# Second scores three steps behind the first, both given alternately to four row strips, and the maxima turned in the result bank's free half

## Chip, cores and metric
One core of one Trainium2 chip. The metric is the device time of one execution in microseconds, median of the runs.

## What is computed
Four layers over x of 4 x 256 x 128 (float32). Each layer is a gated cross-attention and a gated mixture of experts:

```
x = x + tanh(g_xattn[l]) * attention_l(layernorm(x), ctx)     # 16 heads of 8, softmax over 256 keys
x = x + tanh(g_ffn[l])   * experts_l(layernorm(x))            # 8 experts, top 2 (layer 3: top 1)
```
Attention masks: given masks in layers 0 and 1, a band of +-4 keys in layer 2, a distance decay in layer 3. Experts: ReLU with 512 hidden units (0 and 3), GELU with 512 (1), SwiGLU with 128 hidden units and a ninth shared expert (2).

## The kernel before
**Phases and slots.** One phase is one layer of one batch lane, 16 in all. The kernel runs in slots: slot `n` does the attention of phase `n` and, two phases behind (`LAG`), the experts of phase `n - 2` (called `f`). So slots 0 and 1 have no experts; slots 2 to 5 run the experts of layer 0, 6 to 9 of layer 1, 10 to 13 of layer 2, 14 to 17 of layer 3; slots 16 and 17 have no attention. A slot has ten steps `s` (0 to 9), each with one pair of heads (steps 0 to 7) and one expert. Each engine has its order written out by hand, in the same loop over slots and steps, and semaphores couple the engines.

**One pair of heads.** `max_scores(n, s)`: first scores of heads 2s and 2s+1 into the two banks of `smax`. A head has 8 dimensions, its q and k lie in one strip of 32 partitions (`strip(h)`: head modulo 4), so pairs alternate between strips 0, 1 and 2, 3. VectorE adds the mask and takes the row maxima (`reduce_max`), and every second step splits those of four heads in two parts (`split_max`). TensorE turns them (`turn_max`, a product with the identity), VectorE adds them to q (`add_max`, into `qm_stack`). `exp_scores(n, s)`: a bias product (mask, band or decay) and the second scores, with the maximum already taken off, into the two banks of `sexp`; ScalarE takes the exponential (`exponentials`), `times_v` multiplies by v into `cbank`, and `copy_sums`, `turn_sums`, `heads_out`, `turn_heads`, `copy_heads`, `out_project` and `attention_sum` finish the attention.

**One expert.** `up(f, e)` into `hbank`, the activation on ScalarE and, for GELU and SwiGLU, VectorE (`gelu_inner`, `gelu_out`, `glu_hidden`), `down(f, e)` into the first half of `ybank` (256 of 512 columns), `add_expert` on VectorE. In step s the order of TensorE is: `max_scores(s)`, `down(s - 1)`, `up(s + 1)`, heads or sums of the phase before, `turn_max` in odd steps, `exp_scores(s - 2)`. With layer 1 `turn_max` stands ahead of `up`; with layer 2 `exp_scores` stands ahead of `sum_step` and `up` last. `turn_bank` is the first bank of `smax`, and so the first scores of the next even step wait for `qm_ready`; in slots 0 and 1 (`filling`) it is the free half of `ybank`.

**The slot's end.** Step 8 projects k, v and q of the next phase (`kv_project`, `turn`, `q_project`), ScalarE and VectorE split them in a high and a low part (`high_part`, `low_part`), and step 9 spreads them over the strips (`spread_k`, `copy_k_stack`, `spread_q`, `copy_q_stack`). Semaphore counts order every hand-over; `exp_done` counts exponentials, `y_acc` added experts, `hid_ready` hidden halves.

## Time and profile before

| | us |
|---|---|
| median of 3 runs | 873.36 (869.87 to 876.31) |
| the profiled execution | 869.51 |
| its span | 867.8 |
| TensorE busy in the span | 761.7 (88%) |
| VectorE busy | 597.8 (69%) |
| ScalarE busy | 439.1 (51%) |
| mean granted TensorE clock | 0.952 of full speed |

The span is the time between the first and the last instruction of the profile. Busy time of TensorE counts the modelled length of pipelined matmuls, which overlap; where a time on TensorE is wanted, the start of the next group is the better mark. PE is TensorE, PEld its weight loads, DVE VectorE, ACT ScalarE, POOL GpSimd. L534 is the helper that issues every matmul, so its groups are told apart by their tiles.

### The profile page before, as it was taken

To read this page: it belongs to the slowest core of one execution; us is meant where nothing else is said; L and a number is where in the kernel's file an instruction comes from. 1 tells how busy PE (TensorE), PEld (TensorE's weight loads), DVE (VectorE), ACT (ScalarE), POOL (GpSimd) and SP (SyncE) were. 2 spreads that over 40 slices of the span, in tenths; PEclk is the share of its full clock that TensorE was granted. 3 is DMA by queue.
4 is the path that set the end of the run, shared out by engine and by line. 5 is a ranking of instruction groups with operands and counts; after the bars stand their busy time and mean duration, and the time that the engine had idled before them with its cause. 6 is when DMAs were issued, how large, how long until landed. Compare 5 with 4: busy or idle time off the path is not lost.

```text
span 867.8 us, 18220 instructions
## 1 busy us (share of the span) xinstructions
PE 761.7 (88%) x6290; PEld 615.0 (71%) x6320; DVE 597.8 (69%) x2468; ACT 439.1 (51%) x898; POOL 100.7 (12%) x164
## 2 busy tenths in 40 slices
PE   3567999999999798898888988889797999999997
PEld 2343687878787676676777875667565678888987
DVE  4657566666567798895896978967787875665232
ACT  1252545344445697795886863423233354545443
POOL 4757111010000000000010000101010100000000
PEclk9976999999999999998999998967899999999999
DMA  6645001000001130000000000100000000000000
GB/s 164 194 129 147 26 2 37 14 2 2 1 2 49 49 99 2 0 2 2 2 1 2 1 2 26 50 1 2 1 1 1 2 1 2 7 3 2 7 8 7
DMA packets 22154, 22.74 MB, mean 26 GB/s; under 512 B 3104, under 2 KB 15920, under 8 KB 22064
## 3 DMA queue, kind: packets, MB, share of 16 engines
q1 hardware_dynamic: 22064, 21.57, 8.9%
q8 instruction: 53, 0.87, 0.4%
q14 instruction: 37, 0.30, 0.1%
HBM read 21.04 MB, written 0.52 MB: 25 GB/s over the span
## 4 chain that ended last, share of the span: by engine, by line
PE 61%; DVE 16%; ACT 10%; issue 8%; DMA 2%; SPq 2%; POOL 1%; ACTq 0%; DVEq 0%
PE ybank L534 18%; PE hbank L534 16%; PE smax L534 10%; PE sexp L534 9%; PE cbank L534 6%; DVE smax L1078 4%; ACT gelu_t L924 4%; ACT pre_act L924 3%; DVE hidden L1219 3%; DVE acc L1248 2%; PE cbank L662 1%; DMA up_in<-in_up_w 1%; DVE row_max L1078 1%; DVE qm_stack L1098 1%; ACT probs L877 1%
## 5 line engine op out<-in xcount | busy, mean ns | idle before, releaser
L877 ACT ACTIVATE probs<-sexp 128x1024 f32<-128x1024 f32 x96 | 99.0, 1031 | 101.1 <-PE sexp L534 98.7
L534 PE MATMUL ybank<-down_a,hidden 128*128 128x128 f32 x1024 | 129.4, 279 | 1.6 <-DVE acc L1248 1.6
L534 PEld LDWEIGHTS ybank<-down_a,hidden 128*128 128x128 f32 x1024 | 119.2, 192 | 8.2 <-issue 2.3
L534 PE MATMUL hbank<-normed_hi,up_hi 128*128 128x256 f32 x384 | 116.2, 303 | 4.8 <-ACT gelu_t L924 4.1
L1078 DVE CUSTOM_DVE_ANT_0 smax<-smax,mask 128x256 f32<-128x256 f32 x224 | 88.0, 454 | 38.5 <-PE smax L534 30.9
L534 PE MATMUL hbank<-normed_lo,up_hi 128*128 128x256 f32 x384 | 107.8, 281 | 0.0
L534 PE MATMUL hbank<-normed_hi,up_lo 128*128 128x256 f32 x384 | 107.7, 281 | 0.0
L1248 DVE SCALAR_TENSOR_TENSOR acc<-ybank,gate_use,acc 128x128 f32<-128x128 f32 x224 | 67.8, 344 | 43.8 <-PE ybank L534 43.4
L534 PEld LDWEIGHTS hbank<-normed_hi,up_hi 128*128 128x128 f32 x384 | 72.5, 189 | 12.1 <-issue 8.7
L534 PE MATMUL ybank<-down_b,hidden 128*128 128x128 f32 x512 | 66.4, 284 | 7.5 <-issue 7.1
L534 PEld LDWEIGHTS hbank<-normed_lo,up_hi 128*128 128x128 f32 x384 | 72.5, 189 | 0.0
L534 PEld LDWEIGHTS hbank<-normed_hi,up_lo 128*128 128x128 f32 x384 | 72.3, 188 | 0.0
L1078 DVE DVE_READ_ACCUMULATOR2_ANT row_max<- 128x1 f32 x512 | 71.4, 139 | 0.0
L534 PE MATMUL smax<-k_stack,q_stack 32*128 32x256 f32 x480 | 63.7, 342 | 8.5 <-DVE qm_stack L1098 3.7
L914 ACT ACTIVATE hidden<-hbank,hid_bias 128x256 f32<-128x256 f32 x128 | 50.1, 475 | 41.2 <-PE hbank L534 41.2
L534 PEld LDWEIGHTS ybank<-down_b,hidden 128*128 128x128 f32 x512 | 61.5, 197 | 12.0 <-issue 11.0
L534 PEld LDWEIGHTS sexp<-qm_stack,k_stack 32*128 32x128 f32 x512 | 40.7, 196 | 40.5 <-issue 33.1
L534 PE MATMUL sexp<-qm_stack,k_stack 32*128 32x256 f32 x512 | 68.2, 346 | 0.0
L534 PE MATMUL cbank<-probs,v_cols 128*32 128x256 f32 (+1 forms) x1024 | 67.4, 383 | 0.0
L924 ACT ACTIVATE pre_act<-hbank,hid_bias 128x256 f32<-128x256 f32 x128 | 54.2, 483 | 19.4 <-DVE hidden L1219 15.3
L1078 DVE CUSTOM_DVE_ANT_0 smax<-smax,decay 128x256 f32<-128x256 f32 x128 | 50.4, 454 | 19.1 <-PE smax L534 18.8
L413 POOL TENSOR_SCALAR attn_var_eps<-attn_mean_var 128x2 f32<-128x2 f32 x16 | 3.6, 223 | 508.7 <-DVE attn_mean_var L997 508.5
(200 smaller groups left out, 1475.3 us busy)
## 6 DMA issues: line engine op xcount, KB each, us to landing
up_in<-in_up_w SPq DMA_DIRECT2D x24, 256.0 KB, 2.7
pre_act<-in_mask SPq DMA_DIRECT2D x16, 256.0 KB, 2.8
glu_w<-in_glu_w SPq DMA_DIRECT2D x3, 512.0 KB, 5.4
x<-in_x SPq DMA_DIRECT2D x4, 128.0 KB, 2.5
ctx_t<-in_ctx_t SPq DMA_DIRECT2D x4, 128.0 KB, 2.7
out<-x SPq DMA_DIRECT2D x4, 128.0 KB, 1.8
wk<-in_wk SPq DMA_DIRECT2D x1, 256.0 KB, 3.2
wv<-in_wv SPq DMA_DIRECT2D x1, 256.0 KB, 3.6
```

Source lines behind the costliest of these rows:

```text
L413: pool.tensor_scalar(ln.var_eps[:, :], ln.mean_var[:, :, 1], EPS, None, ALU.add)\
L534: return nc.tensor.matmul(o, lhs, rhs, **kw)
L662: last = nc.tensor.transpose(cbank[:, (2 * t + g) * P:(2 * t + g + 1) * P], sums[:, u, first:first + P], ident[:, :])
L877: last = act.activation(probs[:, k % PROBS, :, :, :].rearrange("p j t n -> p (j t n)"), sexp[:, :, :].rearrange("p j n -> p (j n)"), ACT.Exp)
L914: last = act.activation(hidden[:, done % 2, 2 * u + c, :], hbank[:, u, c * S:(c + 1) * S], ACT.Relu, bias=hid_bias[3][:, e, 2 * u + c:2 * ...
L924: last = act.activation(to[:, u, c, :], hbank[:, u, c * S:(c + 1) * S], func, bias=hid_bias[1][:, e, 2 * u + c:2 * u + c + 1])
L1078: last = dve.tensor_tensor_reduce(scores, scores, bias, 1.0, -3.0e38, ALU.add, ALU.max, row_max[:, 2 * s + j, t:t + 1])
L1098: dve.tensor_tensor(qm_stack[:, g % 2, :], turn_bank(n), q_stack[:, g, :].bitcast(F32), ALU.add)\
L1219: dve.scalar_tensor_tensor(out=hidden[:, done % 2, 2 * u:2 * u + 2, :], in0=gelu_t[:, u, :, :], scalar=1.0, in1=pre_act[:, u, :, :], op0=A ...
L1248: last = dve.scalar_tensor_tensor(out=o, in0=y, scalar=g, in1=o, op0=ALU.mult, op1=ALU.add)
```

## The change
The second scores move from two steps behind the first to three: step s does the first scores s and the second scores s - 3, and scores 7 go to step 0 of the next slot (`second_scores`). Where both exist, `both_scores` gives the bias product, then waits for everything, then alternates first and second products over the four strips. The bias now comes ahead of the wait for `qm_ready`. ScalarE's `exponentials` stand at one place in every layer, behind the copies and ahead of `hidden_units`. The maxima are always turned in the second half of `ybank`, at the end of the odd step; so `turn_max` also waits for the expert just added (`y_acc`), `down` of the odd experts waits for `qm_ready`, and `add_max` moves to the start of the next step on VectorE. Sums and heads move one step later. With layer 2 `up` runs two experts ahead, both of an expert's products in one bank of `hbank`, banks in turn, and the choice of experts moves from step 0 to step 1.

```diff
-        def turn_bank(n):
-
-            return ybank[:, S:2 * S] if filling(n) else smax[:, 0, 0:S]
+        def second_scores(slot, s):
+
+            if s == 0:
+                return (slot - 1, STEPS - 1) if 1 <= slot <= PHASES else None
+            return (slot, s - 3) if slot < PHASES and s >= 3 else None
...
-                        pe.wait_ge(qm_ready, GROUPS * n)
+                        pe.wait_ge(max_red, STEPS * n)
...
-                def max_scores(n, s):
+                def wait_first(n, s):
                     if s == 0:
                         pe.wait_ge(k_ready, n + 1)
                         pe.wait_ge(q_ready, n + 1)
-                    elif filling(n):
-                        if s >= 2:
-                            pe.wait_ge(max_red, STEPS * n + s - 1)
-                    else:
+                    elif not filling(n):
                         pe.wait_ge(max_red, STEPS * n + s)
-                        if s % 2 == 0:
-                            pe.wait_ge(qm_ready, GROUPS * n + s // 2)
-                    bank = max_bank(n, s)
-                    for j in range(2):
-                        h = 2 * s + j
-                        for t in range(TT):
-                            last = mm(bank[:, j, t * S:(t + 1) * S], q_stack[strip(h), h // GH, t * P:(t + 1) * P],
-                                      k_stack[strip(h), n % 2, h // GH, :], start=(t == 0), stop=(t == TT - 1),
-                                      skip_group_check=True)
+                    elif s >= 2:
+                        pe.wait_ge(max_red, STEPS * n + s - 1)
+
+                def first_product(n, s, j, t):
+                    h = 2 * s + j
+                    return mm(max_bank(n, s)[:, j, t * S:(t + 1) * S], q_stack[strip(h), h // GH, t * P:(t + 1) * P],
+                              k_stack[strip(h), n % 2, h // GH, :], start=(t == 0), stop=(t == TT - 1),
+                              skip_group_check=True)
+
+                def max_scores(n, s):
+                    wait_first(n, s)
+                    for t in range(TT):
+                        for j in range(2):
+                            last = first_product(n, s, j, t)
                     last.then_inc(max_psum, 1)
 
                 def turn_max(n, g):
...
                     pe.wait_ge(max_lo, GROUPS * n + g + 1)
...
-                    if filling(n) and GROUPS * n + g:
+                    if GROUPS * n + g:
                         pe.wait_ge(qm_ready, GROUPS * n + g)
-                    bank = turn_bank(n)
-                    for t in range(TT):
-                        last = mm(bank[:, t * P:(t + 1) * P], max_parts[:, t, :, :].rearrange("p h r -> p (h r)"),
+                    if not filling(n):
+                        pe.wait_ge(y_acc, experts_before(n - LAG) + 2 * g + 1)
+                    for t in range(TT):
+                        last = mm(ybank[:, S + t * P:S + (t + 1) * P], max_parts[:, t, :, :].rearrange("p h r -> p (h r)"),
                                   ident_r[:, :], start=True, stop=True)
                     last.then_inc(max_turned, 1)
 
-                def exp_scores(n, s):
+                def exp_bias(n, s):
                     layer, b = n // LANES, n % LANES
...
-                    pe.wait_ge(qm_ready, GROUPS * n + s // 2 + 1)
                     if n or s:
                         pe.wait_ge(exp_done, STEPS * n + s)
                     for j in range(2):
                         score_bias(mm, sexp[:, j, :], b, layer)
+
+                def second_product(n, s, j, t):
+                    h = 2 * s + j
+                    return mm(sexp[:, j, t * S:(t + 1) * S], k_stack[strip(h), n % 2, h // GH, t * P:(t + 1) * P],
+                              qm_stack[strip(h), h // GH % 2, :], start=False, stop=(t == TT - 1),
+                              skip_group_check=True)
+
+                def exp_scores(n, s):
+                    exp_bias(n, s)
+                    pe.wait_ge(qm_ready, GROUPS * n + s // 2 + 1)
                     for t in range(TT):
                         for j in range(2):
-                            h = 2 * s + j
-                            last = mm(sexp[:, j, t * S:(t + 1) * S], k_stack[strip(h), n % 2, h // GH, t * P:(t + 1) * P],
-                                      qm_stack[strip(h), h // GH % 2, :], start=False, stop=(t == TT - 1),
-                                      skip_group_check=True)
+                            last = second_product(n, s, j, t)
+                    last.then_inc(exp_psum, 1)
+
+                def both_scores(n, s, m, i):
+
+                    exp_bias(m, i)
+                    wait_first(n, s)
+                    pe.wait_ge(qm_ready, GROUPS * m + i // 2 + 1)
+                    for t in range(TT):
+                        for j in range(2):
+                            last = first_product(n, s, j, t)
+                        if t == TT - 1:
+                            last.then_inc(max_psum, 1)
+                        for j in range(2):
+                            last = second_product(m, i, j, t)
                     last.then_inc(exp_psum, 1)
...
+                            elif layer == 2 and e:
+                                pe.wait_ge(hid_ready, 2 * (done - 1))
                             else:
-                                pe.wait_ge(hid_ready, 2 * done if layer == 2 or e == 0 else 2 * (done - 1) + u + 1)
+                                pe.wait_ge(hid_ready, 2 * done if e == 0 else 2 * (done - 1) + u + 1)
...
                         if layer == 2:
-                            last = mm(hbank[:, u, 0:S], (glu_w1, glu_w3)[u][:, e, :], fn.normed_t[:, :],
...
+                    if n + LAG < PHASES and e % 2 == 1 and e < EXPERTS:
+                        pe.wait_ge(qm_ready, GROUPS * (n + LAG) + (e + 1) // 2)
...
-                    if prev is not None and s == 0:
+                    if prev is not None and s == 1:
                         times_v(prev, GROUPS - 1)
-                    if prev is not None and s == 1:
+                    if prev is not None and s == 2:
                         turn_sums(prev, 1)
-                    if a is not None and s in (4, 6):
-                        times_v(a, s // 2 - 2)
-                    if a is not None and s == 7:
+                    if a is not None and s in (5, 7):
+                        times_v(a, (s - 5) // 2)
+                    if a is not None and s == 8:
...
+                    layer = f // LANES if f is not None else None
+                    ahead = 2 if layer == 2 else 1
                     if f is not None:
-                        up(f, 0)
+                        for e in range(ahead):
+                            up(f, e)
                     for s in range(SLOT_STEPS):
-                        layer = f // LANES if f is not None else None
-                        more = f is not None and s + 1 < experts(layer)
+                        more = f is not None and s + ahead < experts(layer)
+                        second = second_scores(slot, s)
+                        first = a is not None and s < STEPS
...
-                        elif a is not None and s < STEPS:
+                        elif first and second is not None:
+                            both_scores(a, s, *second)
+                        elif first:
                             max_scores(a, s)
+                        if second is not None and (f is None or not first):
+                            exp_scores(*second)
...
-                        turn_next = a is not None and s < STEPS and s % 2
-                        if turn_next and layer == 1:
-                            turn_max(a, s // 2)
-                        if more and layer != 2:
-                            up(f, s + 1)
+                        if more:
+                            up(f, s + ahead)
...
-                        if prev is not None and s == 2:
+                        if prev is not None and s == 3:
                             turn_heads(prev)
-                        if prev is not None and s == 3:
+                        if prev is not None and s == 4:
                             out_project(prev)
-                        if layer not in (2, None):
-                            sum_step(slot, s)
-                            if turn_next and layer != 1:
-                                turn_max(a, s // 2)
-                        if a is not None and 2 <= s < STEPS + 2:
-                            exp_scores(a, s - 2)
-                        if layer in (2, None):
-                            sum_step(slot, s)
-                            if turn_next and layer == 2:
-                                turn_max(a, s // 2)
-                            if more:
-                                up(f, s + 1)
+                        sum_step(slot, s)
+                        if f is not None and first and s % 2:
+                            turn_max(a, s // 2)
...
-                            act.activation(pre_act[:, 0, 0, :], hbank[:, 0, 0:S], ACT.Tanh, scale=0.5)\
+                        elif u == 1:
+                            act.wait_ge(hid_ready, 2 * (done - 1))
+                            act.activation(pre_act[:, done % 2, 0, :], hbank[:, done % 2, 0:S], ACT.Tanh, scale=0.5)\
                                .then_inc(glu_tanh, 1)
 
...
+                        if a is not None and s == STEPS:
+                            copy_sums(a, 0)
...
+                        if prev is not None and s == 3:
+                            copy_heads(prev)
                         if prev is not None and s == 2:
-                            copy_heads(prev)
-                        if prev is not None and s == 1:
                             copy_sums(prev, 1)
-                        if a is not None and s == 3 + HH // 2:
-                            copy_sums(a, 0)
-
-                        glu = f is not None and f // LANES == 2 and s <= STEPS
-                        if glu and 2 <= s and a is not None:
-                            exponentials(a, s - 2)
+                        second = second_scores(slot, s)
+                        if second is not None:
+                            exponentials(*second)
                         if f is not None and s + 1 < experts(f // LANES):
                             hidden_units(f, s + 1)
...
-                        if a is not None and 2 <= s and not glu:
-                            exponentials(a, s - 2)
...
+                        turned = a is not None and s % 2 == 0 and 2 <= s <= STEPS
+                        if turned and f is not None:
+                            add_max(a, s // 2 - 1)
                         if a is not None and s < STEPS:
                             reduce_max(a, s)
                             if s % 2:
                                 split_max(a, s // 2)
-                        if a is not None and f is None and s % 2 == 0 and 2 <= s <= STEPS:
+                        if turned and f is None:
                             add_max(a, s // 2 - 1)
...
-                        if fl == 2 and s == 0:
+                        if f is not None and fl != 2 and s == 0:
+                            make_gates(f)
+                        if fl == 2 and s == 1:
                             choose_experts(f)
-                        if f is not None and s == 0:
                             make_gates(f)
...
-                        if s == 1 and prev is not None:
+                        if s == 2 and prev is not None:
                             heads_out(prev, 1)
-                        if s == 3 and prev is not None:
+                        if s == 4 and prev is not None:
                             attention_sum(prev)
...
```

## Rows read from the trace of the kernel before
**Rows 1.** Stretches: us, busy us (count) of PE, PEld, DVE, ACT, POOL, PEclk, DMA.
```profile
190.50:238.70 48.20, 47.09 (x419) 39.17 (x424) 30.70 (x140) 21.73 (x35) 6.02 (x6) 1.00 0.01 1
287.50:344.60 57.10, 48.55 (x419) 39.10 (x423) 49.91 (x174) 45.55 (x101) 1.85 (x4) 1.00 0.18 52
561.00:610.00 49.00, 44.60 (x287) 32.74 (x288) 34.34 (x158) 13.99 (x35) 2.69 (x6) 0.76 0.00 1
610.00:656.30 46.30, 39.62 (x287) 29.61 (x288) 36.69 (x159) 15.35 (x27) 2.71 (x6) 0.93 0.01 1
```

**Rows 2.** The page's groups: instructions, busy us and mean ns, idle before.
```profile
L877 ACT ACTIVATE probs<-sexp 128x1024 f32<-128x1024 f32 x96 | 99.0, 1031 | 101.1 <-PE sexp L534 98.7
...
L1078 DVE CUSTOM_DVE_ANT_0 smax<-smax,mask 128x256 f32<-128x256 f32 x224 | 88.0, 454 | 38.5 <-PE smax L534 30.9
```

**Rows 3.** Timeline of slot 3, middle steps: start us, us, engine, line, operation.
```profile
161.27 0.39 PE L534 MATMUL sexp<-qm_stack,k_stack 32*128 32x256 f32 x2
161.28 0.39 PE L534 MATMUL smax<-k_stack,q_stack 32*128 32x256 f32 x2
...
161.72 2.05 PE L534 MATMUL ybank<-down_a,hidden 128*128 128x128 f32 x16
...
165.65 0.61 PE L534 MATMUL sexp<-mask,ident_b 128*128 128x512 bf16 x2
166.19 0.50 PE L534 MATMUL sexp<-qm_stack,k_stack 32*128 32x256 f32 x4
...
166.85 2.05 PE L534 MATMUL ybank<-down_a,hidden 128*128 128x128 f32 x16
```

**Rows 4.** Timeline of slot 4, second step and what follows.
```profile
202.11 0.36 PE L534 MATMUL hbank<-normed_hi,up_hi 128*128 128x256 f32 x1
...
203.62 0.60 PE L662 MATMUL cbank<-ident,sums 128*128 128x128 f32 x4
...
203.97 0.42 PE L534 MATMUL smax<-ident_r,max_parts 128*128 128x128 f32 x2
204.42 0.42 DVE L1098 TENSOR_TENSOR qm_stack<-smax,q_stack 128x256 fp32r<-128x256 f32 x1 [1.38 <-PE smax L534]
...
205.43 0.82 PE L534 MATMUL ybank<-down_a,hidden 128*128 128x128 f32 x5
```

**Rows 5.** Timeline of slot 3: the heads' transposes and their copy.
```profile
160.52 0.38 PE L669 MATMUL cbank<-ident,heads_tok 128*128 128x128 f32 x2
...
160.94 0.38 ACT L898 ACTIVATE heads_t<-cbank 128x256 f32<-128x256 f32 x1 [4.75 <-PE cbank L669]
```

**Rows 6.** Timeline of the end of slot 3.
```profile
188.86 0.60 PE L534 MATMUL smax<-attn_normed_t,wq 128*128 128x256 f32 x2
...
189.50 0.38 ACT L844 ACTIVATE q_hi<-smax 128x256 fp32r<-128x256 f32 x1 [1.56 <-PE smax L534]
...
190.39 0.39 PE L534 MATMUL smax<-k_hi,spread_k_high 128*128 128x256 f32 x1
...
191.65 1.28 DVE L1047 TENSOR_SCALAR k_stack<-smax,ones_rows 128x1024 fp32r<-128x1024 f32 x1 [0.75 <-PE smax L534]
...
193.09 0.36 PE L534 MATMUL smax<-q_hi,spread_q_high 128*128 128x256 f32 x1
```

**Rows 7.** DVE's waits in slots 10, 11, 12, 13: us in total, times, longest.
```profile
DVE gelu_t L1227 <- ACT pre_act L930: 2.4, 3, 1.3
...
DVE gelu_t L1227 <- ACT pre_act L930: 8.3, 6, 2.8
...
DVE gelu_t L1227 <- ACT pre_act L930: 5.7, 5, 2.5
...
DVE gelu_t L1227 <- ACT pre_act L930: 5.3, 5, 2.1
```

**Rows 8.** Slot 12 after its start: the timeline, then the table of stretches.
```profile
623.70 0.52 PE L534 MATMUL smax<-ident_r,max_parts 128*128 128x128 f32 x2 [3.66 <-issue]
...
624.00:631.00 7.00, 7.00 (x28) 5.35 (x27) 4.00 (x17) 1.80 (x4) 0.00 (x0) 0.52 0.00 1
```

More of the change, by code:

```diff
@@ L706, in up @@
                         if layer == 2:
[L707 removed]
+                            last = mm(hbank[:, done % 2, u * S:(u + 1) * S], (glu_w1, glu_w3)[u][:, e, :], fn.normed_t[:, :],
                                       start=True, stop=True)
@@ L1226, in glu_hidden @@
                     dve.wait_ge(glu_tanh, done - experts_before(2 * LANES) + 1)
-                    dve.scalar_tensor_tensor(out=gelu_t[:, 0, 0, :], in0=pre_act[:, 0, 0, :], scalar=1.0,
-                                             in1=hbank[:, 0, 0:S], op0=ALU.add, op1=ALU.mult).then_inc(hid_ready, 1)
+                    dve.scalar_tensor_tensor(out=gelu_t[:, done % 2, 0, :], in0=pre_act[:, done % 2, 0, :], scalar=1.0,
+                                             in1=hbank[:, done % 2, 0:S], op0=ALU.add, op1=ALU.mult).then_inc(hid_ready, 1)
                     dve.wait_ge(hid_ready, 2 * done + 1)
-                    dve.wait_ge(up_psum, 2 * done + 2)
                     dve.wait_ge(y_psum, done - 1)
-                    dve.tensor_tensor(hidden[:, done % 2, 0, :], hbank[:, 1, 0:S], gelu_t[:, 0, 0, :], ALU.mult)\
+                    dve.tensor_tensor(hidden[:, done % 2, 0, :], hbank[:, done % 2, S:2 * S], gelu_t[:, done % 2, 0, :], ALU.mult)\
                        .then_inc(hid_ready, 1)
@@ L1334, in _ @@
                             low_part(nxt, "q", q_hi, q_lo, smax[:, 0, S:2 * S])
-                        if fl == 1 and a is not None and s < STEPS and s % 2:
-                            add_max(a, s // 2)
                         if fl == 1 and 1 <= s < EXPERTS:
                             gelu_out(f, s)
-                        if fl not in (1, None) and a is not None and s < STEPS and s % 2:
-                            add_max(a, s // 2)
                         if prev is not None and s == STEPS + 1:
```

5 lines of the change are left out of this document (1 added, 4 removed).

## The prediction
> **What bounds the kernel now.** I read the table of stretches first, one stretch per slot [rows 1]. A slot whose FFN is layer 0 takes 48.2 us and TensorE (PE) is busy for 47.1 of them, VectorE (DVE) for 30.7: PE sets the time. With the layer-1 FFN (57.1 us) DVE is busy for 49.9. With the layer-2 FFN (49.0 and 46.3 us) neither is full and PE's clock is granted at 0.76 and 0.93: the engines wait for each other. So the sixteen attention slots are of three kinds: six bound by PE's order (FFN layer 0 in slots 2 to 5, layer 3 in 14 and 15), four near DVE's limit (6 to 9), four bound by hand-overs (10 to 13). Slots 0 and 1 have no FFN. Then I read the page's groups for unit costs [rows 2], the timeline of one middle step pair, of a slot's second step and of a slot boundary [rows 3 to 6], DVE's waits in the layer-2 slots [rows 7] and the stall that lies in them [rows 8].
>
> **The scores, four strips at once.** In the timeline of before, second scores of step i and first scores of step i+3 already stand side by side in layers 0, 1 and 3: eight 32-row matmuls begin at 161.27 and 161.28 and the next product begins at 161.72, so the eight take 0.45 [rows 3]. Four strips are thus in use already, and there the alternation as such is costed at nothing. What is left are the even steps, where the first scores must wait until DVE has read the turned maxima out of `smax`: 166.19 to 166.85, 0.66. The new bank takes that wait away, so 0.21 is won in steps 4 and 6: -0.4 per PE-bound slot.
>
> The row gives 0.45 for eight. Twelve 256-column matmuls take 1.51 (202.11 to 203.62), 0.126 each [rows 4], so eight in a row would take 1.0. The Trainium skill, page "TensorE: Matmul & The Clock Gate", Part 3, gives a measured factor of 3.07 for four row tiles, though at 512 columns. By it the phase would last 0.33 as an estimate, and the sum would be smaller by the amount of rival C. The row's factor is 2.2, and the sum goes by the row.
>
> **Step 2.** Before, the turn begins at 203.97, DVE's add runs 204.42 to 204.84, the first scores follow, and `down` begins at 205.43 [rows 4]. After, the scores no longer wait, and `down` waits for the add instead: about 204.95. -0.5. In steps 4, 6 and 8 this new wait of `down` lies under bias, 0.54 (165.65 to 166.19), and scores, 0.45 [rows 3], longer than the 0.87 + 0.1 from the turn's start to the end of the add less the turn's own 0.25: nothing. The turn also waits for the expert's sum (`y_acc`). In PE-bound slots `up` (1.51) stands ahead of it and hides that; in layer 2 it makes PE wait for DVE, which is the bound there anyway.
>
> **The heads' copy.** `copy_heads` is now first on ScalarE (ACT) in step 3, ahead of the exponentials of step 0's scores. It waits for `turn_heads`, which PE gives only after `up(4)`. Before, the transposes begin at 160.52 and the copy runs 160.94 to 161.32 [rows 5], +0.80. An exponential of 1024 elements takes 1.03 [rows 2]. So ACT frees `sexp` at +1.83, plus 0.1. PE has only the transposes and a turn left (+0.5), and then `both_scores(4;1)` waits for `exp_done` with the first scores and `down(3)` queued behind it. +1.3 to +1.4 per PE-bound slot, and nothing can go past it. This price has lower bound 1.0 (if copy and exponential overlap as neighbouring records do).
>
> **The slot's end.** ACT's exponentials of scores 5 used to stand ahead of step 8; they now come after `high_part` of q. PE must give scores 6 ahead of `spread_k`, and they wait for those exponentials. Before: q's product 188.86, `q_hi` 189.50 to 189.88, `spread_k` 190.39 [rows 6]. After: 189.88 + 1.03 + 0.1 + 0.54 + 0.45 = 192.0. That is 1.6 later; `turn_sums(a, 0)`, moved into the gap, fills 0.35 (203.62 to 203.97) [rows 4]. +1.2.
> Scores 7 leave this slot's end, but they lay under DVE's copy of the k stack (191.65 to 192.93, `spread_q` at 193.09) [rows 6], which stays: nothing won. They come back in the next slot's step 0, their matmuls beside the first scores, their bias matmuls (0.54) in the open: +0.5. In step 0 `times_v` no longer covers the maxima: four passes of 0.39 (88.0/224) [rows 2] and 0.2 of lag each way against `up` of 1.51: 2.0 - 1.5, of which about 0.3 remains since `up` itself starts with a gap. +0.3.
>
> **Sum of a PE-bound slot:** -0.4 - 0.5 + 1.35 + 1.2 + 0.5 + 0.3 = +2.45. Six of them, less one boundary (slot 15 has no next): +13.5.
>
> **Layer-1 slots.** Boundary, open bias and heads' copy hit here too, partly hidden by DVE; I take two thirds, +1.6 each, between 0 (DVE's 49.9 of 57.1 hides all) and 2.4. `add_max` moves behind `gelu_out` and the exponentials behind the tanh, which shortens the loop ACT - DVE - ACT by one add (0.42) in four steps where DVE still waits: -0.8 each, between 0 and 1.7. Sum +3.
>
> **Layer-2 slots.** `up` runs two experts ahead in two banks, so DVE finds its tanh ready. DVE's waits for it are 2.4, 8.3, 5.7 and 5.3 [rows 7], 21.7 in all. The first of each slot stays (some 1.5 each), and where the clock is low PE is short itself: the stretch 624 to 631 is at 0.52 and PE is busy in all of it [rows 8]. I take 14 won (the two ends: 5, the waits of the steady steps alone; 22, all), against boundary and start of +1.2 each: -9.
> Slots 0 and 1: boundary +0.9 each, and scores that no longer wait for the turn of their own step, about as much back: 0.
>
> **Total** +13.5 + 3 - 9 = +7.5. The profiled execution took 869.5 (span 867.8), so a like one would take 877. It lies 3.9 under the median of the runs shown (873.4), so I forecast 873.4 + 7.5 = 881.
>
> **Rivals.**
> A, not slower: the layer-2 slots free themselves wholly. PE's idle 3.66 ahead of the turn at 623.70 shrinks, since `down`, `up` and `times_v` now lie beside `choose_experts`, and the clock then does not fall to 0.52 afterwards [rows 8]. All 22 of the waits go and the 2.7 that slot 11 (49.0, clock 0.76) lies above slot 12 with its longer passes [rows 1]: another 11. 870, and 864 if the layer-1 loop also gives its full 1.7 per slot and its losses are hidden. For it: the clock fell right after that idle stretch. Against: DVE's own chain there stays, and the turn now waits behind it for `y_acc`. It decides if PE's idle there stays small enough for the clock to hold. The Trainium skill, same page, section "HAM oscillation", says that idle gaps between bursts bring the clock back to half; the trace agrees (0.52 after 3.66 idle).
> B, slower: turn waits for `y_acc`, add waits for the turn, `down` waits for the add: in layer 2 PE and DVE go hand in hand every second step. At 0.5 per pair, 4 pairs, 8 slots of layers 1 and 2: +8 in place of hidden, 889. For it: DVE has no slack there. Against: `glu_hidden`, two passes, stands between and covers the turn. It decides if the turn ends after that.
> C: strict alternation brings the score phase down to 0.33: 0.12 x 6 phases x 6 slots = 4, 877. Against: the phase at 161.27 already starts all four strips within 0.01.
> D: the change does nothing new, since the strips overlapped before and the waits are hidden: 873. Against: the two waits of ACT are in program order.
>
> **Chances.** Forecast 0.45 (own range 875 to 887), A 0.24, B 0.19, C 0.05, D 0.07. Range 864 to 893: A's end below, B and some of the layer-1 bound above. About 1% (8.7) is what a measurement can tell from no change: faster than 864.6 is the lower part of A and what I can't see, 0.17; slower than 882.1 is B, and somewhat under half of the forecast's range, 0.38; within, 0.45.
>
> **What the new profile would show.** PE waiting for ACT `probs` ahead of `sexp` twice per slot, 1.3 in step 4 and 1.1 to 1.5 before `spread_k`; layer-0 slots of about 50.6 in place of 48.2; layer-2 slots of 42 to 46 with small DVE waits for `pre_act`; score phases of 0.45 everywhere. Wrong I would be if the layer-0 slots were not longer (then ACT's order is hidden), or if the layer-2 slots fell below 42.

## The result and the profile after
The changed kernel takes 896.9 us (median of 4 runs, 891.4 to 902.2) against 873.9 (869.9 to 876.3) before: ratio 1.027, 95% interval [1.019, 1.034]. The forecast was 881, its range ended at 893. The profiled execution has a span of 896.9; before it was 867.8, so 29.1 more are to be found. Ratios here and below leave out the few executions that ran in a slower state of the chip (three of e7's ten, one of before on two chips); medians include them.

I cut both spans at the first `spread_k` matmul of each slot. Sums of slots, in us:

| slots | before | after | difference | forecast |
|---|---|---|---|---|
| start, to slot 0 | 15.2 | 15.7 | +0.5 | 0 |
| 0 and 1 (no FFN) | 78.6 | 86.2 | +7.6 | 0 |
| 2 to 5 (FFN layer 0) | 193.5 | 203.5 | +10.0 | } +13.5 |
| 14; 15 to the end (layer 3) | 49.2; 116.3 | 52.0; 117.7 | +2.7; +1.4 | } |
| 6 to 9 (layer 1) | 229.4 | 236.9 | +7.5 | +3 |
| 10 to 13 (layer 2) | 185.6 | 184.8 | -0.8 | -9 |

The page's groups after, to be held against [rows 2]:
```profile
L902 ACT ACTIVATE probs<-sexp 128x1024 f32<-128x1024 f32 x96 | 97.9, 1020 | 67.2 <-PE sexp L536 66.8
...
L1099 DVE CUSTOM_DVE_ANT_0 smax<-smax,mask 128x256 f32<-128x256 f32 x224 | 88.1, 456 | 30.3 <-PE smax L536 22.3
...
L536 PE MATMUL sexp<-mask,ident_b 128*128 128x512 bf16 x128 | 43.2, 422 | 29.9 <-ACT probs L902 29.8
```
ScalarE (ACT) and VectorE (DVE) do the same work in the same time, and ACT idles less ahead of its exponentials (67.2 against 101.1). The largest new wait stands in the last line: TensorE (PE) sits 29.8 us ahead of the bias product until ACT has emptied `sexp`. With the other layers' bias products its waits ahead of `sexp` for ACT are 43.5 us, where they were 2.2 before.

The stretches after, one slot each (columns as in [rows 1]): slots 0, 1, 4, 6, 11, 12.
```profile
15.70:62.10 46.40, 30.96 (x145) 17.43 (x145) 23.81 (x98) 12.59 (x19) 27.54 (x32) 0.81 0.48 140
62.10:101.90 39.80, 32.01 (x194) 18.35 (x192) 23.40 (x102) 12.30 (x16) 18.83 (x26) 0.70 0.46 123
...
203.80:254.60 50.80, 47.20 (x424) 38.49 (x422) 31.10 (x139) 21.62 (x34) 5.74 (x6) 1.00 0.01 1
305.50:366.10 60.60, 50.30 (x425) 40.27 (x423) 50.28 (x173) 45.51 (x99) 1.85 (x4) 0.97 0.16 46
588.00:630.80 42.80, 33.30 (x288) 25.48 (x286) 33.72 (x159) 12.91 (x34) 2.69 (x6) 0.96 0.00 1
630.80:679.20 48.40, 38.25 (x289) 29.80 (x287) 36.42 (x158) 14.46 (x28) 2.69 (x6) 0.89 0.01 1
```
Slot 4 has PE as busy as before (47.20 against 47.09) in 2.6 us more: pure waiting. Slot 11 is 6.1 shorter than before and its clock holds at 0.96 (0.76 in [rows 1]); slot 12 is 2.1 longer. A whole slot is not alike from run to run: e3 below has the same code in slots 0 and 1 as the changed kernel and took 81.7 us there against 86.2, and e7 has before's code in layer 1 and took 230.6 against 229.4.

The two waits that the prediction placed in slot 4, in the timeline after:
```profile
227.33 0.38 ACT L923 ACTIVATE heads_t<-cbank 128x256 f32<-128x256 f32 x1 [4.33 <-PE cbank L694]
...
227.61 1.02 ACT L902 ACTIVATE probs<-sexp 128x1024 f32<-128x1024 f32 x1
...
228.77 0.59 PE L536 MATMUL sexp<-mask,ident_b 128*128 128x512 bf16 x2 [1.31 <-ACT probs L902]
229.29 0.38 PE L536 MATMUL smax<-k_stack,q_stack 32*128 32x256 f32 x2
229.30 0.39 PE L536 MATMUL sexp<-qm_stack,k_stack 32*128 32x256 f32 x2
...
229.73 1.27 PE L536 MATMUL ybank<-down_a,hidden 128*128 128x128 f32 x9
...
252.22 0.38 ACT L869 ACTIVATE q_hi<-smax 128x256 fp32r<-128x256 f32 x1 [1.56 <-PE smax L536]
252.50 1.02 ACT L902 ACTIVATE probs<-sexp 128x1024 f32<-128x1024 f32 x1
...
253.66 0.59 PE L536 MATMUL sexp<-mask,ident_b 128*128 128x512 bf16 x2 [1.04 <-ACT probs L902]
254.19 0.50 PE L536 MATMUL sexp<-qm_stack,k_stack 32*128 32x256 f32 x4
254.62 0.39 PE L536 MATMUL smax<-k_hi,spread_k_high 128*128 128x256 f32 x1
```
ACT waits 4.33 for the heads' transposes with an exponential queued behind it whose scores are long there; PE then waits 1.31. At the slot's end the exponentials follow `q_hi`, and PE waits 1.04. The score phase lasts 0.44 (229.29 to 229.73), as before [rows 3]: the strict alternation adds nothing to strips that already overlapped.

### The profile page after: what moved, and what is told of

It is laid out like the page before. It is cut to its first block, busy times and chain, and to the rows that moved or that the text cites. A ratio compares the mean times of both kernels' runs of the same rounds, so it can differ in the third digit from the quotient of the medians.

```text
span 896.9 us, 18258 instructions
## 1 busy us (share of the span) xinstructions
PE 758.7 (85%) x6320; PEld 611.6 (68%) x6320; DVE 599.7 (67%) x2468; ACT 434.6 (48%) x898; POOL 99.9 (11%) x164
## 4 chain that ended last, share of the span: by engine, by line
PE 62%; DVE 18%; ACT 9%; issue 6%; DMA 2%; SPq 2%; POOL 1%; DVEq 0%; ACTq 0%
PE ybank L536 20%; PE hbank L536 14%; PE smax L536 11%; PE sexp L536 8%; DVE smax L1099 6%; PE cbank L536 5%; ACT probs L902 4%; DVE gelu_t L1231 2%; DVE row_max L1099 1%; DMA up_in<-in_up_w 1%; ACT gelu_t L949 1%; DVE hidden L1240 1%; DVE acc L1268 1%; PE cbank L687 1%; ACT pre_act L949 1%
## 5 line engine op out<-in xcount | busy, mean ns | idle before, releaser
L902 ACT ACTIVATE probs<-sexp 128x1024 f32<-128x1024 f32 x96 | 97.9, 1020 | 67.2 <-PE sexp L536 66.8
L536 PE MATMUL ybank<-down_b,hidden 128*128 128x128 f32 x512 | 71.1, 297 | 5.5 <-issue 2.8
L536 PEld LDWEIGHTS ybank<-down_b,hidden 128*128 128x128 f32 x512 | 65.7, 208 | 9.8 <-issue 7.7
L536 PE MATMUL sexp<-mask,ident_b 128*128 128x512 bf16 x128 | 43.2, 422 | 29.9 <-ACT probs L902 29.8
L536 PEld LDWEIGHTS smax<-k_stack,q_stack 32*128 32x128 f32 x480 | 37.3, 192 | 41.7 <-issue 20.1
L934 ACT ACTIVATE hidden<-hbank 128x512 f32<-128x512 f32 x64 | 37.8, 599 | 49.4 <-PE hbank L536 46.5
```

Source lines behind the costliest of these rows:

```text
L536: return nc.tensor.matmul(o, lhs, rhs, **kw)
L902: last = act.activation(probs[:, k % PROBS, :, :, :].rearrange("p j t n -> p (j t n)"), sexp[:, :, :].rearrange("p j n -> p (j n)"), ACT.Exp)
L934: act.activation(hidden[:, done % 2, 2 * u:2 * u + 2, :].rearrange("p c n -> p (c n)"), hbank[:, u, :], ACT.Relu).then_inc(hid_ready, 1)
```

## The experiments
Theory one: ACT's order (heads' copy, slot-end copies and tanh ahead of exponentials) makes PE wait. Theory two: PE's time is set by the hand-overs through the result bank, so other waits take over when ACT's go. All ratios are to the kernel before on the same chip, with their 95% intervals.

**1 to 4: ACT's order.** In the changed kernel, on ScalarE only:
```diff
 e1 (step 3)      e2 (step 8)           e3 (layer 1, not s = 3)
-copy_heads       +exponentials(5)      +exponentials
 exponentials(0)   copy_sums, copies,    gelu_tanh
+copy_heads        k_hi, q_hi           -exponentials
                  -exponentials(5)
```
e1 moves the heads' copy behind the exponentials, e2 the exponentials of scores 5 ahead of the slot's-end copies, e3 the exponentials ahead of the tanh. e4 gives ACT the exponentials first in every step:
```diff
                     for s in range(SLOT_STEPS):
+                        second = second_scores(slot, s)
+                        if second is not None:
+                            exponentials(*second)
                         if f is not None and f // LANES == 1 and s < EXPERTS:
                             gelu_tanh(f, s)
...
-                        second = second_scores(slot, s)
-                        if second is not None:
-                            exponentials(*second)
```


> The changed kernel with one move: on ScalarE in step 3 the heads' copy stands behind the exponentials of scores 0, not ahead of them. Theory one (ScalarE's order makes TensorE wait): the wait of 1.3 us before the scores of step 4 goes in the six slots bound by TensorE, 0.5 to 1 in the layer-1 slots: 50.9 us slots become 49.6, in all 9 to 11 us less than the changed kernel (896.9), about 887. Theory two (the hand-overs between turn, add, expert sum and down are the cost, and take over as soon as ScalarE's waits go): less than 4 us.

> The changed kernel with one move: on ScalarE in step 8 the exponentials of scores 5 stand ahead of the copies and of the high parts of k and q. Theory one: spread_k comes 1.2 us earlier in slots with the layer-0 and layer-3 experts, 0.9 in the others, at 15 slot ends: 15 us less, about 882. Theory two: the slot end is bound by the k and q chain itself (the copies start later now), less than 5 us.

> The changed kernel with one move, in the four layer-1 slots alone: on ScalarE the exponentials stand ahead of the tanh of the step, not behind it (step 3 excepted). The changed kernel's slots 6 and 7 are 3.4 and 2.1 us longer than before, 8 and 9 are 1.1 and 0.8. Theory one: TensorE's waits for probs there (4.6 us in slot 6, 2.8 in slot 8) make the half of it: 4 to 6 us less in all, about 892. Theory two: VectorE bounds these slots and the exponentials push the tanh back: 0, or 2 us more.

> The changed kernel with all three moves: ScalarE begins every step with the exponentials. Theory one: the sum of the three single runs within 3 us, near 870 to 874. Theory two: a new wait takes over, and the sum is missed by 8 us or more.

| kernel | us | ratio | slots 2-5, each | slots 6-9 | slots 10-13 | 0 and 1 |
|---|---|---|---|---|---|---|
| changed | 896.9 | 1.027 | 50.9 | 236.9 | 184.8 | 86.2 |
| e1 | 884.0 | 1.013 [1.010, 1.017] | 49.4 | 236.9 | 184.6 | 82.6 |
| e2 | 884.7 | 1.015 [1.012, 1.018] | 49.7 | 236.0 | 183.4 | 81.5 |
| e3 | 890.0 | 1.023 [1.019, 1.028] | 50.9 | 230.3 | 184.8 | 81.7 |
| e4 | 861.0 | 0.986 [0.981, 0.991] | 48.2 | 223.4 | 180.8 | 84.4 |

PE's waits for other engines in slot 4 (us in total, times, longest), before and then after:
```profile
PE smax L534 <- DVE qm_stack L1098: 0.6, 1, 0.6
PE sexp L534 <- issue: 0.3, 2, 0.2
```
```profile
PE sexp L536 <- ACT probs L902: 2.4, 2, 1.3
PE hbank L536 <- ACT ffn_normed_t L874: 0.7, 1, 0.7
PE smax L536 <- DVE row_max L1099: 0.3, 1, 0.3
PE ybank L536 <- DVE qm_stack L1119: 0.2, 1, 0.2
```
In e4 the first of these four is gone and the other three read the same, so nothing came in its place. e1 takes 1.47 off a PE-bound slot, e2 1.22, e4 2.65: the two add up, and the slot is at 48.2 again as before. Theory one holds there, theory two falls. Its figure for e4 was missed all the same: 861.0 us where it said 870 to 874. In layer 1 e3 gives 6.6 and e4 13.5 over the four slots: e1 and e2 alone give 0 and 0.9 there, and much more once the tanh is out of the way too. PE's waits for ACT in slot 6, after and in e3:
```profile
PE sexp L536 <- ACT probs L902: 4.6, 6, 1.0
```
```profile
PE sexp L536 <- ACT probs L902: 2.0, 2, 1.0
```
Four of the six go with e3; the two left fit those that e1 and e2 take away. So the full order is worth more than its parts: from slot 2 to the end e4's span is 32.5 us shorter than the changed kernel's, and the three parts have 24.2 together. In the PE-bound slots both are 15; the surplus is in layer 1 (6.0) and layer 2 (2.4). e4 is faster than the kernel before.

**5: the lag in slots 0 and 1.** On e4, the two slots without FFN have their second scores two steps behind again:
```diff
+            if filling(slot):
+                return (slot, s - 2) if s >= 2 else None
             if s == 0:
-                return (slot - 1, STEPS - 1) if 1 <= slot <= PHASES else None
+                return (slot - 1, STEPS - 1) if LAG < slot <= PHASES else None
```


> The changed kernel with ScalarE's exponentials first in every step, and in slots 0 and 1 the second scores two steps behind again (given by themselves, none carried over into slot 1 or 2); everything else three behind. Slots 0 and 1 took 45.2 and 39.2 us with three behind in the same kernel, and 41.7 and 37.0 in the kernel before. Theory one (the lag itself costs the two filling slots, whose steps end on one exponential per 3 us or so and which now end a step's work later): both slots come back to within 1 us of the kernel before, 42 + 37.5 us, the sum 4 to 6 us lower than without this edit, about 856 us in all. Theory two (their extra time comes from the wait for weights and a cold clock, and varies from run to run): slots 0 and 1 stay at 83 to 84 us together, and the time at 859 to 863 us.


863.9 us, 0.993 [0.990, 0.997]; slots 0 and 1 at 85.2 together (84.4 in e4). The lag by itself is not what lengthens them.

**6: scores 7 back in their own slot.** On e4, `second_scores` gives None in step 0, and step 9 ends with scores 7, whose exponentials stand second on ACT, ahead of the copies for `turn(fn, prev)`.


> The changed kernel with ScalarE's exponentials first, and second scores 7 and their exponentials brought back from the next slot's step 0 to their own slot's last step. Theory one (as predicted: carried over, scores 7 cost about 0.5 us in each slot, for their bias stands in the open and spread_k and up(0) are pushed back): the PE-bound slots go from 48.2 to 47.7 us, 3 to 5 us less in all, 857 us. Theory two (the carried scores give step 9 to the heads and the turned stacks, and bringing them back puts an exponential of 1.03 us ahead of the copies that the next slot starts from): each slot 0.5 to 1.0 us longer, 48.7 to 49.2 us, 868 to 873 us in all.


903.9 us, 1.039 [1.032, 1.045]: the slots 2 to 5 take 51.1 each, 2.9 more than in e4, beyond theory two's 1.0. The slot boundary of e6, in the timeline, then the table of stretches:
```profile
203.44 1.02 ACT L904 ACTIVATE probs<-sexp 128x1024 f32<-128x1024 f32 x1 [1.21 <-PE sexp L536]
...
204.37 0.38 ACT L882 ACTIVATE normed_hi<-hbank 128x256 fp32r<-128x256 f32 x1
204.63 0.39 ACT L876 ACTIVATE ffn_normed_t<-hbank 128x256 f32<-128x256 f32 x1
205.07 0.61 PE L536 MATMUL hbank<-router,ffn_normed_t 128*128 128x8 f32 x4 [1.67 <-ACT ffn_normed_t L876]
```
```profile
206.60:208.60 2.00, 2.00 (x19) 0.70 (x17) 0.66 (x5) 1.13 (x2) 0.91 (x1) 0.54 0.00 0
```
The copies wait behind the last exponentials and PE idles 1.67 for them (0.75 in e4). The router's product begins 3.97 after `spread_k` (201.10), in e4 2.19 (196.24, 198.43): +1.8. Then the clock is granted at 0.54 for the next two microseconds and the sixteen `times_v` matmuls take 1.91 instead of 1.07: +0.8. It is the mirror of e1 and e2: there a copy stood ahead of an exponential that PE waited for, here an exponential stands ahead of a copy that PE waits for, and it is paid twice. This run therefore says what that place on ACT costs, not what the carry is worth; with the exponentials 7 behind the copies it was not tried.

**7 and 8: one part alone, on the kernel before.** e7 gives it the two-ahead `up` of layer 2 (bank `done % 2`, halves for the two products). e8 turns the maxima in `ybank` everywhere, with the waits for `y_acc` and `qm_ready` and the add in the next step; the second scores stay two behind and by themselves. In layer 1 the turn moves behind `up`; in layer 2 it stays ahead of `up`, where the changed kernel has `up` first.
```diff
 e7
+                    ahead = 2 if f is not None and f // LANES == 2 else 1
...
-                                up(f, s + 1)
+                                up(f, s + ahead)
 e8
-            return ybank[:, S:2 * S] if filling(n) else smax[:, 0, 0:S]
+            return ybank[:, S:2 * S]
...
+                    if not filling(n):
+                        pe.wait_ge(y_acc, experts_before(n - LAG) + 2 * g + 1)
```


> The kernel before with one part of the change alone: in layer 2's feed-forward the up products go two experts ahead, with both halves of an expert in one bank's two halves and tanh and product on alternating buffers. The four layer-2 slots took 44.2, 48.9, 46.3 and 46.2 us before, and 45.6, 42.9, 48.4 and 48.0 in the changed kernel. Theory one (the part frees layer 2 by itself, since VectorE no longer waits 21.7 us for the tanh, and the changed kernel lost that again to the turn in the result's bank and to later heads): the four slots fall by 8 to 12 us in all, 860 to 864 us. Theory two (only the second of the four had a wait that ends anything, and the other three are bound by VectorE's own chain): that slot falls by 5 to 6 us, the other three stay within 0.5 us, 866 us. The slots of the other layers stay as they are in both.

> The kernel before with one part of the change alone: the turned maxima go to the result bank's free half in all slots, behind the up products, and are added at the next step's start; the second scores stay two behind and by themselves. Theory one (this hand-over is what took layer 2's gain back, since the turn must wait until the expert's sum has left the bank and the next expert's product for the added maxima): layer-1 slots 1 to 2 us longer each, layer-2 slots 1.5 to 2.5 us longer each, PE-bound slots shorter by 0.3 to 0.9 us since the first scores of an even step don't wait for the maxima, 877 to 883 us in all. Theory two (the hand-over is covered, as the same bank halves are free by then): no layer-1 or layer-2 slot longer by over 0.5 us, 866 to 871 us.


e7: 873.1 us, 0.997 [0.994, 1.000]. The four layer-2 slots take 44.0, 45.6, 51.3 and 48.5, in all 189.4 against 185.6. The second won 3.4, the third lost 5.0 and the fourth 2.3: neither theory had a loss. Its single executions lie between 864.9 and 883.8, so these slots are one draw; that two ahead wins nothing by itself rests on the ratio. e8: 913.0 us, 1.047 [1.042, 1.051]. Layer 1 takes 248.8 (+19.4), layer 2 213.0 (+27.4), the slots 2 to 5 the same 193.3. Stretches of e7 (slot 12), then of e8 (slots 7 and 10):
```profile
607.10:658.40 51.30, 45.59 (x286) 33.66 (x286) 36.74 (x159) 14.49 (x28) 2.69 (x6) 0.80 0.01 1
```
```profile
350.00:413.40 63.40, 53.68 (x428) 43.56 (x428) 49.69 (x173) 45.39 (x99) 1.85 (x4) 0.92 0.01 1
...
536.10:591.40 55.30, 49.16 (x289) 35.63 (x289) 38.12 (x163) 19.05 (x45) 2.69 (x6) 0.69 0.11 29
```
In slot 12 of e7 the clock is 0.80 where it was 0.93 [rows 1], and PE is busy for 45.59 instead of 39.62 with the same matmuls (x286, x287): the lost 5.0 come with PE running slower. In e8's slot 10 the clock is 0.69. The next `up` there stands in PE's queue behind a turn that waits for `y_acc`:
```profile
561.29 0.69 PE L534 MATMUL ybank<-ident_r,max_parts 128*128 128x128 f32 x2
561.78 2.02 PE L534 MATMUL hbank<-ffn_normed_t,glu_w 128*128 128x256 f32 x4
563.39 0.42 DVE L1227 SCALAR_TENSOR_TENSOR gelu_t<-pre_act,hbank 128x256 f32<-128x256 f32 x1 [2.07 <-ACT pre_act L930]
```
DVE waits for its tanh for 52.8 us over the four layer-2 slots, where it was 21.7 [rows 7], and PE waits 24.3 for DVE's expert sums. The changed kernel has no `up` behind such a turn, so these 27.4 are probably not the bank's alone. How much is the order, the bank or the clock was not tried apart.

**9: second scores of slots 0 and 1 back behind the projections.** On e5, PE gives them behind `q_project`, ACT their exponentials behind the copies.
```diff
+                        if second is not None and f is None:
+                            exp_scores(*second)
```


> The changed kernel with exponentials first in the later slots; in slots 0 and 1 the second scores are two steps behind and stand behind the projections again, and their exponentials behind the copies, as in the kernel before. Slots 0 and 1 took 44.8 and 40.5 us with the lag undone alone, 45.2 and 39.2 without that, 41.7 and 37.0 in the kernel before; TensorE's bias product for the second scores took 634 ns at the end of slot 0 there and 379 ns in the kernel before. Theory one (the place of the second scores, 1.8 us ahead of the key projection in step 8 and ahead of spread_k in step 9, is what lengthens the two slots): 41 to 43 and 36.5 to 38 us, the time 5 to 7 us lower, 856 to 858 us. Theory two (the steps of the sums, one later, and the clock level that TensorE happens to have at those ends, decide): the slots stay within 1 us of 44.8 and 40.5 us, 861 to 864 us.


861.1 us, 0.990 [0.986, 0.994]; 42.1 + 40.5. Slot 0 is near its old time, slot 1 is not, and slot 2 takes 49.0 (48.2 in e4). Theory one got slot 0, but neither slot 1 nor the time (856 to 858); and e10 below has slot 0 at 42.7 without this edit, so not even that can be put down to it.

**10: `up` one expert ahead in layer 2.** On e4:
```diff
-                    ahead = 2 if layer == 2 else 1
+                    ahead = 1
```


> The changed kernel with exponentials first, and layer 2's up products one expert ahead instead of two. The four layer-2 slots took 45.6, 42.8, 46.5 and 46.0 us with two ahead. Theory one (two ahead is what makes the second of them, 42.8 us, shorter than the 48.9 us before, and it pays in the others too): 6 to 12 us more over the four, 868 to 873 us. Theory two (two ahead alone gave the kernel before nothing, so the gain of these slots is that of the up products' new place ahead of the sums and of the second scores' lag): within 2 us of the same, 859 to 863 us. The other slots are the same in both.


857.1 us, 0.987 [0.979, 0.994]. As a ratio that is no gain over e4 (0.986); the slots show it. All four are shorter: 44.1, 41.3, 44.7, 44.6, in all 174.6 against 180.8. The kernels with two ahead and ACT's new order have 180.8, 180.9 and 180.9 there (e4, e5, e9), those with one ahead 174.6 and 175.0 (e10, e12). Both theories expected more time or none, so both missed. The start of slot 13 in e4, then in e10:
```profile
650.89 0.39 PE L536 MATMUL smax<-k_hi,spread_k_high 128*128 128x256 f32 x1 [0.15 <-DVE q_lo L1040]
...
655.83 1.99 PE L536 MATMUL hbank<-ffn_normed_t,glu_w 128*128 128x256 f32 x8
...
658.86 0.43 DVE L1099 CUSTOM_DVE_ANT_0 smax<-smax,decay 128x256 f32<-128x256 f32 x1 [0.52 <-PE smax L536]
```
```profile
644.76 0.39 PE L536 MATMUL smax<-k_hi,spread_k_high 128*128 128x256 f32 x1 [0.15 <-DVE q_lo L1040]
...
649.70 1.13 PE L536 MATMUL hbank<-ffn_normed_t,glu_w 128*128 128x256 f32 x4
...
652.13 0.42 DVE L1099 CUSTOM_DVE_ANT_0 smax<-smax,decay 128x256 f32<-128x256 f32 x1
```
With two ahead the slot opens with both experts' products, 1.99 instead of 1.13, ahead of the first scores, and DVE's first maxima start 7.97 after `spread_k` instead of 7.37. That is 0.6 of the 1.4 that this slot lost; I did not follow the rest. Some of it is clock: slots 12 and 13 have 0.96 in e10 and 0.93 in e4, and slot 11, 41.3 us at 0.96 in e10, takes 42.5 at 0.92 in e12 with the same code. Slot 10 has the 1.5 without it (0.92 in e10, 0.93 in e4).

**11: the turn back in `smax`.** On e4, from slot 2 on the turn goes to `smax` behind `up`, the add is in the odd step, and even steps' first scores wait for it.
```diff
+            return ybank[:, S:2 * S] if filling(n) else smax[:, 0, 0:S]
...
+                        if s % 2 == 0:
+                            pe.wait_ge(qm_ready, GROUPS * n + s // 2)
```


> The changed kernel with exponentials first, and with the turned maxima back in the first scores' bank and added in the odd step itself from slot 2 on; the turn stands behind the up products. Theory one (the hand-over in the result's bank costs, since it cost the kernel before 19 us in layer 1 and 27 us in layer 2): layer 1's slots 2 to 4 us shorter in all, layer 2's 4 to 8 us, PE-bound slots 0.3 to 0.9 us longer each, for the first scores of an even step wait for the added maxima, about 855 to 860 us. Theory two (with second scores three behind and paired, the hand-over is covered, and moving the turn back puts the maxima's chain of 1.6 to 2 us of VectorE between two steps' scores): every slot from 2 on 1 to 3 us longer, 875 to 890 us.


866.5 us, 0.995 [0.991, 0.999], so slower than e4. Slots 2 to 5 193.0 (192.9), layer 1 224.5 (223.4), layer 2 182.8 (180.8). Neither theory's size: in the changed kernel the new bank is worth some 3 us from slot 2 on, where alone it cost the kernel before 47. What differs is the place of the second scores (lag, and place in the step) and, in layer 2, that `up` stands ahead of the turn; which of them makes the hand-over cheap was not told apart.

**12: everything together.** e9 with `ahead = 1`, and in slots 0 and 1 also the sums, the heads' transposes and the output projection one step earlier, as before the change (`late` is 0 there, 1 later).
```diff
-                    if a is not None and s in (5, 7):
-                        times_v(a, (s - 5) // 2)
+                    if a is not None and s - late(slot) in (4, 6):
+                        times_v(a, (s - late(slot) - 4) // 2)
```


> The changed kernel with exponentials first from slot 2 on, layer 2's up products one expert ahead, and in slots 0 and 1 the whole order of the kernel before: second scores two behind and behind the projections, the sums, the heads' transposes and the output projection each one step earlier again. So far slots 0 and 1 took 78.6, 78.1 and 77.7 us together in the kernel before and its two variants, and 81.5 to 86.2 us in all with the changed order, 82.7 us with only the scores put back. Theory one (the sums and heads one step later are what lengthens slot 1, whose previous slot's heads they are, and slot 0's end): 41 to 42.5 us and 36.8 to 37.5 us, 78 to 79.5 us together, and a time of 850 to 854 us, below the best so far of 857. Theory two (the clock level at those ends decides, and the order of the sums does nothing): 82 to 84 us together, 855 to 859 us.


851.6 us, 0.981 [0.977, 0.985], the fastest of all. Slots 0 and 1 take 42.1 + 34.7 = 76.8. The stretches of slot 1 in e9, then of slots 0 and 1 in e12:
```profile
57.60:98.10 40.50, 34.11 (x190) 19.06 (x193) 23.34 (x102) 12.81 (x18) 22.44 (x32) 0.63 0.48 129
```
```profile
15.10:57.20 42.10, 29.53 (x144) 16.74 (x144) 23.17 (x96) 12.45 (x19) 24.12 (x24) 1.00 0.51 148
57.20:92.00 34.80, 27.39 (x193) 15.16 (x193) 23.73 (x103) 12.90 (x18) 22.59 (x33) 0.80 0.55 150
```
Slot 1 fell by 5.7 and PE's busy time in it by 6.7, with the same matmuls, as the clock rose from 0.63 to 0.80. Theory one has the time; slot 1 fell 2 us further than it said. So the order of the sums and heads decides. That it acts largely through the clock is argued from one profile of each kernel, not shown.

## Why the prediction was right and wrong
- **PE-bound slots, +2.45 each: right in the sum and in its two large steps.** Measured +2.65 (50.9 against 48.2), six slots and the tail +14.1 against +13.5. Heads' copy 1.35: the wait is 1.31 and e1 gives back 1.47. Slot's end 1.2: the wait is 1.04 and e2 gives back 1.22. The other four terms (-0.4, -0.5, +0.5, +0.3) sum to -0.1, and e4, which has only them, is at 48.2 like before: 0.0. That sum is right partly by luck. The first two are what the new bank should win, 0.9; with the bank alone the slots hardly move (e8: 193.3 for four against 193.5; e11 against e4: 193.0 and 192.9). Before, PE's wait for the added maxima stood once in a slot (0.6, above), not in three steps. By subtraction the 0.8 for the carried scores was too much as well. PE's waits for `ffn_normed_t` (0.7) and `row_max` (0.3) are new in their place, and the first of them the prediction does not name.
- **Score phase, nothing from the alternation: right**, 0.44 against 0.45. Rival C falls, and the row's factor of 2.2 was the one to go by.
- **Layer 1, +3: the term was mis-sized, measured +7.5.** "Partly hidden by DVE" took two thirds of the PE-bound losses. ACT's order costs 13.5 there (after against e4), 3.4 per slot, above my upper bound of 2.4. 6.6 of it is that the exponentials also moved behind the tanh (e3), which I had booked as a gain. The gain of the rest is 6.0 (e4 against before), 1.5 per slot where I took 0.8.
- **Layer 2, -9: this step failed, measured -0.8.** It said that `up` two ahead lets DVE find its tanh ready and wins 14 of 21.7. DVE's waits for its tanh in slots 10 to 13, in all 21.7 before [rows 7], are now, in the changed kernel, in e7 and in e10:
```profile
DVE gelu_t L1248 <- ACT pre_act L954: 10.7, 8, 2.6
```
```profile
DVE gelu_t L1230 <- ACT pre_act L933: 18.2, 11, 2.6
```
```profile
DVE gelu_t L1248 <- ACT pre_act L954: 8.8, 6, 2.6
```
Half of them went, but not by `up` two ahead: with that alone 18.2 stay (e7), and with one ahead again 8.8 (e10; 7.9 in e4). And two ahead did not win time: alone it makes the kernel before no faster (e7), and undoing it in the changed kernel wins 6.2 in these slots (e10). The later first scores are the part of this that was followed. ACT's order costs a further 4.0 (e4). What remains of the change is a gain of 11.0 (e10, 174.6, against before, 185.6). What carries it stays open: `up` ahead of the sums and the turn, first and second products side by side, which layer 2 did not have before, and the higher clock of slot 11 (0.96 against 0.76) are candidates that no run takes apart.
- **Slots 0 and 1, 0: this step failed, measured +7.6.** "About as much back" was argued, not worked out from a row, and no cost at all was put to the sums and heads moving a step later where no FFN covers them. e12 shows that restoring that order, with the scores' place (e9), takes the loss back in full. The size of the loss varies: in the eight kernels that keep the changed order there, they took 81.5 to 86.2, and in the three with the old one 77.7 to 78.6. The changed kernel's 86.2 is the highest of the eight; their mean lies 5.1 above that of the three, which is nearer to what the order costs than 7.6.
- **The rivals.** A came true in one slot only (11, clock 0.96). A's lower end, 864, was also added up wrongly: its own terms (9.8 under 870) give 860. B, hand in hand through the result bank: the waits are there, PE sits 27.8 us ahead of `ybank` for DVE in the changed kernel's layer-2 slots, but they are not what the change lost, since e11 takes the bank out and is slower. With only that part the kernel before loses six times my price (e8), some of it probably by the order named there. D fell with e1 and e2.
- Together: of the profiled spans' +29.1 the forecast had +7.5. The other 21.6 are layer 2 (8.2), slots 0 and 1 (7.6), layer 1 (4.5), and 0.5 each of the PE-bound slots and the start, up to rounding. The medians lie 22.9 apart, since the profiled execution of before was one of its faster ones.

## What to carry to other kernels
On an engine that works in order, put first in each step the instruction whose output buffer the bound engine wants back next, and put what waits for a late producer behind it; here one such reordering turned a loss of 2.7% into a gain of 1.4%. A wait in a trace is worth nothing until a row shows that it ends a stretch, and which part of the change takes it away. Work that runs ahead, put at the head of a stage, pushes back the first instruction that the next engine needs; count that. When steps are moved, work out their cost also in the stages where nothing covers them.

## What the runs showed of the hardware
- An idle stretch of 1.67 us in a slot that is otherwise nearly full (e6) was followed by two microseconds at a granted clock of 0.54; with 0.75 in the same place (e4), and with the 1.31 and 1.04 of the changed kernel's slot 4, the slot stayed at 1.00. I had priced waits by their length alone. The Trainium skill, page "TensorE: Matmul & The Clock Gate", section "HAM oscillation", says that gaps between bursts send the clock back to half; the e6 row agrees.
- In slots 0 and 1 much of PE's work ran at the half level. The bias product and the key projection near the end of slot 0, before and after:
```profile
52.70 0.67 PE L534 MATMUL smax<-ctx_t,wk 128*128 128x256 f32 x2 [0.61 <-DVE qm_stack L1098]
...
55.04 0.59 PE L534 MATMUL sexp<-mask,ident_b 128*128 128x512 bf16 x2
```
```profile
52.91 1.08 PE L536 MATMUL sexp<-mask,ident_b 128*128 128x512 bf16 x2
54.64 1.22 PE L536 MATMUL smax<-ctx_t,wk 128*128 128x256 f32 x2
```
The same two products take 1.08 instead of 0.59 and 1.22 instead of 0.67. In e12 the bias matmuls of slot 0 (ns min/median/max; the median over the kernel before is 379) are as slow:
```profile
L542 PE MATMUL sexp<-mask,ident_b x12: 585/619/634, 27.9 to 49.5; 128*128 128x512 bf16 x12
```
Yet its stretch 15.10:57.20 shows PEclk 1.00. Early in this run the duration of a known matmul was the better witness of the clock than the column.
